# A mixture-of-experts stage repacked: 24 experts in order of their tokens, two experts in some tiles as column tiles

### What does this kernel compute?

```python
glog = xf @ Wg + bg                                   # 4 groups
gtop, gidx = jax.lax.top_k(glog, 2)                   # the best 2 groups
ggate = jax.nn.softmax(gtop, axis=-1)
...
etop, eidx = jax.lax.top_k(elog, 2)                   # the best 2 of 8 experts in each
egate = jax.nn.softmax(etop, axis=-1)
w = ggate[:, :, None] * egate
comb = zeros((N, 32)).at[token, gidx * 8 + eidx].add(w)
h = jax.nn.gelu(jnp.einsum('nd,edm->nem', xf, W1) + b1, approximate=False)   # 192 -> 768
y = jnp.einsum('nem,emd->ned', h, W2) + b2                                   # 768 -> 192
out = jnp.einsum('ne,ned->nd', comb, y)
```

### What was edited?

The first eight experts keep a tile each. The other 24 are ranked by their tokens on the chip, and their numbers are read back by the engines to address weights, biases and lists. By rank they get 160, 96 or 64 slots, eight of each. An expert with 160 slots fills a tile and 32 slots of the next, whose other 96 belong to an expert with 96; experts with 64 share a tile in pairs. So there are 28 tiles, 12 of them with two experts. In such a tile the operands of the W1 part change places: the slots are stationary, as four column tiles of 32 or two of 64, and 384 hidden columns move; the result is copied to SBUF (DVE) and transposed back (TensorE), Gelu runs for each expert apart (12 pieces), and the W2 part is done by column tile too. The five fixed extra tiles are gone; tokens beyond the slots of their expert go through a loop that runs only if there are any, ten tiles a round, one after the other. A tile of two experts makes two adds. There are three sums in DRAM; at the end they are loaded to SBUF in three parts, added on DVE and stored.

```diff
+FIXED = NSLOT
+RANKED = NE - FIXED
+BIG = 8
+MID, SMALL, EXTRA = 96, 64, 32
+PARTS = tuple([((0, CAP, e, 0),) for e in range(FIXED)]
+              + [p for l in range(FIXED, FIXED + 2 * BIG, 2) for p in (((0, CAP, l, 0),), ((0, MID, l + 1, 0), (MID, CAP, l, CAP)))]
+              + [((0, SMALL, l, 0), (SMALL, CAP, l + 1, 0)) for l in range(FIXED + 2 * BIG, NE, 2)])
+RANK_OF_LOAD = tuple([r for i in range(BIG) for r in (i, BIG + i)] + list(range(2 * BIG, RANKED)))
+TILES = len(PARTS)
+NSUM = 3
...
+        def column_tiles(s):
+
+            size = min(hi - lo for lo, hi, l, start in PARTS[s])
+            for lo, hi, l, start in PARTS[s]:
+                for a in range(lo, hi, size):
+                    yield a, a + size, l % NSLOT
+
+        def facts_step(g):
+
+            return (0, 1, GROUP)[g] if g <= 2 else g * GROUP - 5
+
+        def slots_step(g):
+
+            return (1, 1, GROUP + 1)[g] if g <= 2 else (g - 1) * GROUP
...
+            sp.wait_ge(ord_ready, 1)
+            for l in range(FIXED, NE):
+                e = sp.value_load(ordi[0:1, l - FIXED:l - FIXED + 1], min_val=0, max_val=NE - 1)
+                sp.wait_ge(w2_done, (l - NSLOT if l < FIXED + NSLOT else (l - NSLOT) | 1) + 1)
+                sp.dma_start(slot(l % NSLOT), wx[bass.ds(e, 1)].rearrange("a p c -> p (a c)")).then_inc(ld_ring[l % NSLOT], 16)
...
+            with sp.Fori(0, OVER_ROUNDS) as i:
                 with sp.If(n_over > i * OVER):
                     sp.wait_ge(w2_done, TILES)
                     for q in range(OVER):
-                        over_weights(i, q, 0, x_ring)
-                        sp.wait_ge(x_w2, turn(i, q))
+                        over_weights(i, q, 0, ld_ring[0])
+                        sp.wait_ge(w2_done, turn(i, q, TILES))
                         sp.sem_inc(x_turns, 1)
+                        sp.wait_ge(x_added, i * (16 * OVER) + 16 * (q + 1))
+                        sp.sem_inc(x_turns, 1)
+
+            sp.wait_ge(out_init, 16)
+            sp.wait_ge(xn_stored, 16)
+            for k in (1, 2, 0):
+                sp.wait_ge(added[k], 16 * adds(k))
+            for b in range(NT // 2):
+                two = slice(2 * b, 2 * b + 2)
+                for to, total in ((h1, out_v), (h2, acc_v), (un, acc2_v)):
+                    sp.dma_start(to[:, two], total[:, two]).then_inc(ld_total[b], 16)
+            for b in range(NT // 2):
+                two = slice(2 * b, 2 * b + 2)
+                sp.wait_ge(total_ready, 2 * (b + 1))
+                sp.dma_start(out_v[:, two], h1[:, two]).then_inc(stored, 16)
...
+                if mixed(s):
+                    mixed_hidden(s)
+                else:
+                    hidden_of(PARTS[s][0][2] % NSLOT, s % 2, h_mm)
+
+            def mixed_hidden(s):
+
+                k = s % 2
+                for b in range(2):
+                    for lo, hi, r in column_tiles(s):
+                        low = slot(r)[:, 0:W1A].rearrange("p (q two c) -> p two q c", two=2, c=128)[:, b]
+                        mm(PS[lo:hi, 2 * k + b, 0:NMC // 2 * CAP], xgT[:, k, b, lo:hi], low, True, False, skip_group_check=True)
+                tiles = list(column_tiles(s))
+                for lo, hi, r in tiles:
+                    for b in range(2):
+                        part = high_part(b)
+                        last = mm(PS[lo:hi, 2 * k + b, 0:NMC // 2 * CAP], xgT[part, k, 1 - b, lo:hi], slot(r)[part, W1A:W1A + W1B],
+                                  False, True, skip_group_check=True)
+                        if hi == CAP:
+                            last.then_inc(h_mm, 1)
+
+            def hidden_transposes(s):
+
+                k, i = s % 2, mixed_to(s)
+                for b in range(2):
+                    pe.wait_ge(pre_ready, 2 * i + b + 1)
+                    for q in range(NMC // 2):
+                        last = pe.transpose(PS[:, 2 * k + b, q * CAP:(q + 1) * CAP], pre[:, b, q * 128:(q + 1) * 128], ident)
+                    last.then_inc(preT_mm, 1)
 
             def output(s):
 
                 k = s % 2
                 if s >= 2:
                     pe.wait_ge(y_ready, s - 1)
-                for m in range(NMC):
-                    pe.wait_ge(gelu_done, s * NMC + m + 1)
-                    last = mm(PS[:, 4 + k, 0:D], hT[:, k, m], w2_rows(s % NSLOT, m), m == 0, m == NMC - 1)
+                order_m = (0, 2, 4, 1, 3, 5) if mixed(s) else range(NMC)
+                for n, m in enumerate(order_m):
+                    pe.wait_ge(gelu_done, gelus(s) + len(PARTS[s]) * (n + 1))
+                    if mixed(s):
+                        for lo, hi, r in column_tiles(s):
+                            last = mm(PS[lo:hi, 4 + k, 0:D], hT[:, k, m, lo:hi], w2_rows(r, m), n == 0, n == NMC - 1, skip_group_check=True)
+                    else:
+                        last = mm(PS[:, 4 + k, 0:D], hT[:, k, m], w2_rows(PARTS[s][0][2] % NSLOT, m), n == 0, n == NMC - 1)
                 last.then_inc(w2_done, 1)
 
...
+                if mixed(s):
+                    hidden_transposes(s)
             output(TILES - 1)
...
+                if mixed(s):
+                    k, i = s % 2, mixed_to(s)
+                    for b in range(2):
+                        act.wait_ge(preT_mm, 2 * i + b + 1)
+                        for m in range(b, NMC, 2):
+                            for (lo, hi, l, start), bias_of in zip(PARTS[s], bias):
+                                act.activation(hT[:, k, m, lo:hi], PS[:, 2 * k + b, m // 2 * CAP + lo:m // 2 * CAP + hi], ACT.Gelu,
+                                               bias=bias_of(m)).then_inc(gelu_done, 1)
+                else:
+                    act.wait_ge(h_mm, 2 * (s + 1))
+                    for m in range(NMC):
+                        gelu(s % 2, s % 2, m, bias[0](m), gelu_done)
+                for g in range(GROUPS):
...
-                    pool.wait_ge(added[s % 2], 16 * (s // 2))
-                add(y_s[:, s % RING], s, s % 2, added[s % 2])
+                for n, (lo, hi, l, start) in enumerate(PARTS[s]):
+                    a = adds_to(s - 1) + n
+                    if a >= NSUM:
+                        pool.wait_ge(added[a % NSUM], 16 * (a // NSUM))
+                    at_rows = idx[0:hi, s:s + 1] if n == 0 else idx2[0:hi - lo, mixed_to(s):mixed_to(s) + 1]
+                    add(y_s[lo:hi, s % RING], at_rows, a % NSUM, added[a % NSUM])
...
-            pool.dma_start(out[0:N].rearrange("n d -> (n d)").rearrange("(a b) -> a b", a=64),
-                           acc[0:N].rearrange("n d -> (n d)").rearrange("(a b) -> a b", a=64), accum_op=ALU.add, max_dma_last_dim=6912).then_inc(merged, 16)
...
+                for lo, hi, l, start in PARTS[s]:
+                    o = oh[:, g % 2, :, at_o + lo:at_o + hi]
+                    p = l - FIXED
+                    if p < 0:
+                        last = one_hot(o, posm[:, :, l:l + 1])
+                        continue
+                    if start == 0:
+                        e = dve.value_load(ordi[0:1, p:p + 1], min_val=0, max_val=NE - 1)
+                        dve.tensor_scalar(ppos[:, :, p:p + 1], posm[:, :, bass.ds(e, 1)], 0.0, None, ALU.add).then_inc(ppos_ready, 1)
+                        dve.tensor_copy(pfacts[:, :, p], facts[:, :, bass.ds(e, 1)].rearrange("p t a r -> p t (a r)")).then_inc(pfacts_ready, 1)
+                        dve.wait_ge(ppos_ready, p + 1)
+                    last = one_hot(o, ppos[:, :, p:p + 1], start, hi - lo)
+                last.then_inc(oh_ready, 1)
 
...
+            def hidden_copy(s):
+
+                i = mixed_to(s)
+                dve.wait_ge(h_mm, 2 * (s + 1))
+                if i >= 1:
+                    dve.wait_ge(preT_mm, 2 * i)
+                for b in range(2):
+                    dve.tensor_copy(pre[:, b], PS[:, 2 * (s % 2) + b, 0:NMC // 2 * CAP]).then_inc(pre_ready, 1)
+
+            def ranks():
+
+                keys = ov[:, 5, 0:RANKED]
+                numbers = cst[:, CC_NUM:CC_NUM + RANKED]
+                dve.wait_ge(cnt_read, 1)
+                step(dve.scalar_tensor_tensor(out=keys, in0=ov[:, 6, FIXED:NE], scalar=float(NE), in1=numbers, op0=ALU.mult, op1=ALU.subtract))
+                settle()
+                step(dve.tensor_tensor(order, keys.unsqueeze(1).to_broadcast([128, RANKED, RANKED]),
+                                       keys.unsqueeze(2).to_broadcast([128, RANKED, RANKED]), ALU.is_gt))
+                settle()
+                step(dve.tensor_reduce(rank, order, AX_X, ALU.add))
+
+            def expert_order():
+
+                numbers = cst[:, CC_NUM:CC_NUM + RANKED]
+                settle()
+                step(dve.tensor_tensor(order, rank.unsqueeze(1).to_broadcast([128, RANKED, RANKED]),
+                                       cst[:, CC_RANK:CC_RANK + RANKED].unsqueeze(2).to_broadcast([128, RANKED, RANKED]), ALU.is_equal))
+                settle()
```

(154 more changed lines are left out.)

222 lines of the change are left out of this document (101 added, 121 removed).

### What does the profiler show before the change?

One profiled execution on the slowest core, in us unless ns is written; L12 is line 12 of the kernel. 1 busy time (PEld: TensorE's weight loads), 2 busy tenths in 40 slices (PEclk: granted clock), 3 DMA queues, 4 the chain that ended last, 5 costly groups with the idle time before them and its releaser, 6 DMA issues.

```text
span 415.3 us, 6889 instructions
## 1 busy us (share of the span) xinstructions
PE 360.7 (87%) x2536; PEld 314.5 (76%) x2536; DVE 247.2 (60%) x427; ACT 187.2 (45%) x424; POOL 220.1 (53%) x159
## 2 busy tenths in 40 slices
PE   2589399889999999996559999999999999999950
PEld 2579255678898988884437889989898989899950
DVE  3596763899898999897596546443333435312110
ACT  4692045987667668730112333443333433334310
POOL 3692523379957666781021377575365555655440
PEclk9969689899999999999556999999999999999995
DMA  7880000203434343549912399999999999992322
GB/s 225 272 309 18 1 0 14 104 2 131 151 124 166 119 148 133 165 172 427 410 75 71 134 284 277 294 278 304 287 276 290 304 283 269 302 282 50 38 32 44
DMA packets 20198, 75.45 MB, mean 182 GB/s; under 512 B 2965, under 2 KB 10450, under 8 KB 15210
## 3 DMA queue, kind: packets, MB, share of 16 engines
q1 hardware_dynamic: 12978, 67.25, 45.8%
q0 software_dynamic: 7184, 7.72, 10.9%
HBM read 69.67 MB, written 5.74 MB: 182 GB/s over the span
## 4 chain that ended last, share of the span: by engine, by line
PE 71%; DVE 9%; POOL 8%; issue 5%; DMA 3%; SPq 1%; POOLq 1%; DVEq 0%
PE PS L440 67%; POOL ring L1071 4%; DMA work<-in_w_sh 3%; PE PS L724 2%; POOL work L337 2%; PE PS L725 1%; PE PS L485 1%; DVE PS L1189 1%; DVE st L1232 1%; DVE work L1428 1%; POOL work L1080 1%; DVE PS L1322 1%; POOL st L1040 1%; DVE h L1251 0%; DVE h L1350 0%
## 5 line engine op out<-in xcount | busy, mean ns | idle before, releaser
L970 ACT ACTIVATE work<-PS,par 128x128 f32<-128x128 f32 x222 | 61.4, 375 | 116.3 <-PE PS L440 116.3
L440 PE MATMUL PS<-work 128*128 128x128 f32 (+4 forms) x732 | 100.8, 310 | 1.5 <-ACT work L939 1.5
L440 PE MATMUL PS<-ring,work 72*128 72x144 f32 (+3 forms) x672 | 99.2, 300 | 0.4 <-ACT work L939 0.4
L440 PEld LDWEIGHTS PS<-ring,work 72*128 72x128 f32 (+1 forms) x672 | 93.5, 190 | 5.4 <-issue 1.7
L440 PEld LDWEIGHTS PS<-work 128*128 128x128 f32 (+2 forms) x732 | 92.6, 189 | 6.5 <-issue 3.0
L337 POOL TENSOR_TENSOR work<-work 128x1152 f32<-128x1152 f32 x23 | 61.5, 2677 | 22.3 <-DVE work L1328 19.6
L1322 DVE TENSOR_TENSOR_SCAN PS<-work,PS 128x1152 f32<-128x1152 f32 x24 | 61.4, 2560 | 5.0 <-PE PS L440 3.9
L1109 POOL DMA_INDIRECT work<-xn,idx x37 | 39.3, 1063 | 45.8 <-issue 21.7
L1510 DVE COPY work<-PS 128x256 f32<-128x256 f32 x37 | 15.7, 425 | 72.0 <-PE PS L725 72.0
L440 PE MATMUL PS<-work,cst 128*128 128x288 f32 x206 | 56.9, 420 | 1.2 <-POOL work L337 1.0
L440 PE MATMUL PS<-work,ring 128*128 128x128 f32 (+1 forms) x480 | 49.7, 290 | 0.6 <-DVE work L1510 0.4
(11 more groups left out here) (165 smaller groups left out, 311.5 us busy)
## 6 DMA issues: line engine op xcount, KB each, us to landing
ring<-in_wx SPq DMA_DIRECT2D x20, 1152.0 KB, 7.8
work<-in_wx SPq DMA_DIRECT2D x17, 1152.0 KB, 8.3
work<-bc SPq DMA_DIRECT2D x24, 576.0 KB, 3.7
work<-in_w_sh SPq DMA_DIRECT2D x2, 1215.0 KB
work<-in_x_t SPq DMA_DIRECT2D x2, 729.0 KB
work<-in_w_sh SPq DMA_DIRECT2D x1, 810.0 KB
win_s<-in_w_in SPq DMA_DIRECT2D x1, 768.0 KB
work<-xn,idx POOLq DMA_INDIRECT x37, 6.1
```

Source lines behind the costliest of these rows:

```text
L440: return pe.matmul(o, a, b, start=start, stop=stop, **k)
L970: act.activation(hT[:, k, m], PS[:, 2 * b + m % 2, (m // 2) * CAP:(m // 2 + 1) * CAP], ACT.Gelu, bias=bias).then_inc(done, 1)
```

### How long did it take before?

| what | before |
|---|---|
| median time of 3 runs (lowest, highest) | 416.53 us (413.63, 416.60) |
| the profiled execution's own time / its span | 417.15 us / 415.3 us |
| TensorE matmul busy, share of the span | 360.7 us, 87% |
| DVE / ACT / POOL busy | 247.2 / 187.2 / 220.1 us |
| moved by DMA | 75.45 MB |
| from 240 to 360 us: PE busy, granted clock | 120 of 120 us, 1.00 |
| the same stretch: DMA share, rate by 40 us | 0.95, 0.94, 0.96; 287, 293, 283 GB/s |
| from 180 to 200 and 200 to 210 us (weight loads ahead of the stage): DMA share, rate | 0.85, 0.94; 348, 374 GB/s |

### What was predicted before the run?

TensorE was taken to bound the stage: tiles save 26 us (174 to 148), ranking adds 2, the tail saves 2, DMA takes back 5, giving about 395 us, range 382 to 427 us.

### What happened to the run time?

New time over old: 0.941, so faster.

The changed kernel takes 391.38 us (median of 4 runs, 390.26 to 391.78) where the kernel before takes 415.99 us (4 runs, 413.63 to 416.60). The ratio is 0.941, 95% interval 0.938 to 0.944: 24.6 us, or 5.9%, faster.

The account below looks back on a forecast made before the run.

Parts of the forecast that it names:

- 28 tiles against 37: TensorE's stage: 37 tiles take 174 us; 16 single tiles at 75 us plus twelve shared at 73 us take 148 us.
- TensorE bounds the stage, and a tile costs 4.71 us: Kernel before, 240 to 360 us: TensorE busy throughout at granted clock 1.00; one tile 4.71 us, its W2 part 2.03 us.
- A tile of two experts at 6.1 us: Shared tile: W1 2.7 us, W2 2.0 us, transposes about 0.9 us, changes of tiling and slot lists 0.5 us.
- the 73 us reckoned: TensorE's stage after the change: the twelve tiles of two experts, at 6.1 us each.
- The strongest case against: Float32 passes starting in program order: four-column tiles take 10.9 us instead of 6.1 us, total about 433 us; no separate chance given.
- Two microseconds less in the ending: Tail of 16.6 us after the last matmul: load, add and store replace the DRAM-to-DRAM add, 2 us less.
- Five microseconds back to the DMA engines: DMA engines, at 0.95 and losing five loads, take back 5 us by pairs of loads and twelve more adds.
- Two microseconds for ranking and ordering on VectorE: Ahead of the early tiles, ranking and ordering on VectorE add about 2 us.
- 19 us were forecast: Stage: 26 us less from the tiles, with 5 us taken back by DMA and 2 us added by ranking.

### Why was the prediction right, and in which steps it was wrong?

The prediction was 395 us, range 382 to 427 us, faster with 0.54; the kernel takes 391.4 us. The direction was right, and so was TensorE as the limit. The stage shrank by 11 us more than forecast and the ending came out 5.8 us worse. These errors, each larger than the 3.6 us between 395 and 391.4 us, cancel in part, so that the number came so close is in part luck. Below, the stage is the time from the first token transposes to the last W2 matmul, and the ending is what follows it.

**The main cause of the gain is the five extra tiles.** The kernel before, with only its five fixed extra tiles left out (and with them the 49 token-expert pairs beyond 128 of an expert), takes 391.44 us: 24.7 us less than before, all of the gain, and the same as the changed kernel. Of it 23.7 us are five times the 4.74 us of a tile, since TensorE is the limit. What the ranking and the pairing do for this is to give the fullest experts up to 160 slots, so that the extra tiles are not needed on this data. The prediction priced 28 tiles against 37 and did not set the five apart. No run has 32 tiles of one expert that also hold the 49 pairs.

**The rest of the change cancels out.** With the pairing alone undone, 32 single tiles under the new ranking, three sums and ending took 395.44 us. So pairing saves 4.1 us, and ranking, sums and ending together cost 4.0 us (395.44 against 391.44 us), of which 3.3 us are the ending (16.7 us, and 13.4 us in the old kernel's 32 tiles). Set against the kernel before on its own chip, the two are 3.4 and 3.6 us. Pairing saves so little because it drops four tiles of 4.74 us (19.0 us) and makes twelve others dearer, 8 x 0.93 + 4 x 0.78 = 10.6 us. That is 8.4 us by the pace. Between the two stages (156.2 and 150.7 us) 5.5 us are left, because the last tile is now one of two experts: from the last token transposes to the last matmul are 11.5 us (359.33 to 370.81 us), and 8.7 us with single tiles (368.20 to 376.89 us). The ending gives back another 1.8 us (16.7 against 18.5 us); the last tile has two adds, one after the other, where a single tile has one.

**That TensorE bounds the stage, and a tile costs 4.71 us: right.** It stayed busy for 119.0 of 120 us after, and the steady pace before was 4.74 us.

**A tile of two experts at 6.1 us: too high.** It measured 5.67 us with four column tiles and 5.52 us with two, so the twelve cost about 6 us less than the 73 us reckoned. The mechanism was right: float32 column tiles run four at a time, 45 ns of the engine a pass against 180 ns. The W1 part took about 2.2 us where 2.7 us were reckoned, and W2 2.0 us as reckoned. The prediction priced all passes of W1 alike, at 0.34 us for four; those over 128 rows took 92 ns of the engine each and those over 64 rows 55 ns, a difference that the kernel before has too (125 against 78 ns).

**The strongest case against, that two passes on one column tile in program order halve the overlap and make 433 us: it did not come.** 48 passes of 192 columns took about 2 us. With that order, 24 pass times would be 4.1 us. The order is not without effect: with all matmuls of a column tile placed together the same 48 passes took 6.1 us and the kernel 428.5 us (one run).

**Two microseconds less in the ending: wrong in sign.** It grew by 3.8 us, from 14.7 to 18.5 us. The prediction saw a DRAM-to-DRAM add replaced by load, add and store, but not the nine loads that one queue issues at 0.49 us each, nor the second add of the last tile. From the last landing to the end it is 11.4 us against 8.5 us. It also took the second-to-last tile's end, 398.7 us, for the last matmul, which ended at 400.63 us. With two sums and the old ending together the kernel was no faster, 394.6 us: the adds then waited for each other and the stage grew by 4.0 us.

**Five microseconds back to the DMA engines: it did not come.** Their share fell to 0.82 to 0.88 and TensorE waited for no transfer; a run with single tiles kept TensorE full at a share of 0.98.

**Two microseconds for ranking and ordering on VectorE: did not show.** The first four steps of the stage take 15.67 us in both kernels (219.93 to 235.60 and 220.11 to 235.78 us). The stage began at 218.65 and 219.93 us in the two traces without ranking and between 219.06 and 220.71 us in the four with it, so that a cost below about 1 us would not be seen.

In sum, the stage shrank by 30.0 us where 19 us were forecast (26 less 5 and less 2), and the ending cost 3.8 us where it was to save 2 us.

### What carries over to other kernels?

Where one engine is full, price a repacking by the number of units that it removes and by what each merged unit costs more, apart: here five tiles for the overflow of a few experts cost 24.7 us, and merging 24 tiles into 20, with its helpers, came out even (4.1 us won, 4.0 us spent). Look at what each helper (a third sum, a longer ending) adds after the full engine is done, as it adds to the time one for one; count DMA issues on one queue there, at about half a microsecond each. Even a merge that saves little may be what lets the cheaper layout hold all the data.

### What did the runs show of the hardware?

- Float32 matmuls of 128 x 32 column tiles, two passes each, run four at a time when neighbours in the program lie on different column tiles: 45 ns of the engine a pass of 192 columns, against 180 ns into the full array.
- The overlap does not need strict turns: four passes in a row on one column tile cost nothing (a step of 5.22 against 5.20 us), twelve in a row made 48 passes take 6.1 us instead of 2.2 us. The Trainium skill, "PSUM — Partial Sum Buffer", section Engine vs sequencer instructions, says that matmuls start and complete in program order; strict starts in the kernel's order would have made the four in a row cost about 3 us a part (13 pass times of 0.33 us instead of 4), which this run does not show. In its records three W1 passes even start (326.57 us) before the last three W2 passes (326.73 to 327.06 us), which come first in the program. Completion order was not measured, nor how the two passes of neighbours are placed in the instruction stream.
- A float32 pass over 64 rows took less of the engine than one over 128 rows: 55 against 92 ns with 384 columns into column tiles of 32, 78 against 125 ns with 128 columns into the full width.
- One queue issued the nine loads at the end about 0.49 us apart.
- With 32 single tiles, TensorE was busy for 30 of 30 us at a DMA share of 0.98: the share was no sign of a limit here.
